# A DLRM tower on one core: gathers gated by one-hots, four PSUM banks for a tile's products, five late gathers, turns moved

## The chip, the cores and the metric

The kernel runs on one core of one Trainium2 chip. Its time is the device time of one execution in microseconds, as a median over runs. The engines are TensorE (PE, and PEld for its weight loads), VectorE (DVE), ScalarE (ACT), GpSimd (POOL) and the sync engine (SP), which here only issues DMAs.

## The reference

Twenty-seven embedding tables of 128 columns each are looked up for 512 samples. For each sample all 27 vectors are multiplied with each other, and the 351 products of two different features, with 16 dense values behind them, go through three layers. Everything is float32.

```
e = stack([tbl_f[ids[:, f]] for f in range(27)], axis=1)        # 512 x 27 x 128
z = einsum('bfd,bgd->bfg', e, e)[:, tril_i, tril_j]             # 512 x 351
h = concatenate([z, dense_ctx], axis=1)                         # 512 x 367
h = maximum(h @ W_top1 + b_top1, 0)                             # 512
h = maximum(h @ W_top2 + b_top2, 0)                             # 256
y = h @ W_top3                                                  # 512 x 1
```

## The kernel before, in words

The instructions of each engine are written out by hand, in the order in which they run; semaphores order the engines among each other.

*Lookups.* Thirteen small tables (1000 rows, the last 1250) are looked up by matmuls. A table lies in SBUF as 8 chunks of 128 rows (the last has 10). ACT rounds a table to `high` (L626), DVE subtracts that from the table to get `low` (L495, two inputs in SBUF), and DVE compares the table's row of ids with the chunk's row numbers to make a one-hot of 128 x 512 for each chunk (L514), 7 of a table's 8; ACT makes the last in two steps (L644, L649). PE multiplies `high` and `low` of a chunk with its one-hot, two matmuls of 512 columns (L281, L283), into one of two banks `ps_l`. ACT copies the finished table's result to `ET` (L655). The ring of one-hots has ten places, `low` has two, `high` three. SP issues row f and table f as the ring frees up (L184 to L193). At the start SP issues the ids, the two halves of table 0, waits for the first half, and then issues row 1, table 1, row 2, table 2; ACT's queue issues row 0.

*Gathers and turns.* The other fourteen tables are gathered by POOL with indirect DMAs (L257), 14 for each of the four tiles of 128 samples, 56 in all, numbered n = 0 to 55; they land in `X`, which holds two tiles. The 14 features of a tile come in four groups of 4, 4, 4 and 2. PE transposes a group (`turn(n)`, L298, n = 0 to 15, four for each tile) into one of two banks `ps_x`, and ACT copies it to `ET` (L660; DVE does so for turns 12 and 14, L521). Gathers 9 to 43 wait for a count of finished chunks, the later ones for a count of finished quarters of products.

*Products.* A tile's products are made in four quarters of 16 pairs of samples, each 16 matmuls of 54 columns (L319; the profile counts 32 instructions of them). Quarter e goes to bank `ps_g[e % 2]`; DVE evicts the even ones (L528 to L531), ACT the odd ones (L667 to L670), three copies each. When a tile's four quarters are evicted, DVE transposes them to rows (`lay`, L540), DVE and ACT pack the 351 products (`pack`, L547, L676), PE transposes these (`turn_z`, L338) and ACT copies that to `ZT` (L681). A quarter waits until its bank is evicted:

```
if e >= 2 and e % 2 == 0:
    pe.wait_ge(g_dve, e)
if e >= 2 and e % 2 == 1:
    pe.wait_ge(g_act, e - 1)
```

*Layers.* The samples go through the three layers in parts of 256, 128 and 128 (L354, L371, L384). The first part is placed between tile 2's and tile 3's products on PE, with turns 12 to 15 between its layers. The first two parts use the banks `ps_l`, the third `ps_x`.

*Order on PE around the change.* look_up(0) to look_up(12), with turn(0) to turn(7) between them (the last, turn(7), behind look_up(12)); three fills; products of tile 0; turns 8 and 9; products of tile 1; turn_z(0); turns 10 and 11; two quarters of tile 2; turn_z(1); the other two quarters; the first part's layers. ACT's copies stand in an order that answers to it. PSUM has eight banks: two `ps_l`, one `ps_z`, one for the fills, two `ps_x`, two `ps_g`.

Of the kernel before, what the change touches and what calls it, by code (L numbers as in the profile page):

```python
# [14 lines left out]
P = 128  # L15
DMA = 16
# [46 lines left out]
CHUNKS_BEFORE = {n: min(CHUNK_AT[N_LOOK], 5 * n // 2 - 20) for n in range(9, 44)}  # L63
QUARTERS_BEFORE = {n: min(8, n - 43) for n in range(44, TILES * N_GATHER)}
# [22 lines left out]
def build(nc, dense_ctx, ids_rows, ids_look, looked, tables, W_top1, b_top1, W_top2, b_top2, W_top3, y):  # L87
# [12 lines left out]
    with ExitStack() as ctx:  # L100
        def sb(name, shape, dt=F32):
            return ctx.enter_context(nc.sbuf_tensor(name, shape, dt))
# [31 lines left out]
        y_sb = sb("y_sb", [1, batch])  # L134

        ps_l = [ps(f"ps_l{i}", [P, 512]) for i in range(2)]
        ps_z = ps("ps_z", [P, 512])
        ps_fill = ps("ps_fill", [P, P])
        ps_x = [ps(f"ps_x{i}", [P, 4, P]) for i in range(2)]
        ps_g = [ps(f"ps_g{i}", [P, 512]) for i in range(2)]  # L140

# [39 lines left out]
        def _(sp):  # L181
# [29 lines left out]

            sp.dma_start(ids_all[:, :, :], ids_rows.rearrange("(t p) f -> p t f", t=TILES)).then_inc(ids_in, DMA)
            for h in range(2):
                sp.dma_start(half(tbl[:, 0, :], h), half(looked[0], h)).then_inc(half_in[h], DMA)

            sp.wait_ge(half_in[0], DMA)
            load_row(1)
            load_table(1)
# [18 lines left out]
        @block.gpsimd  # L237
        def _(pool):
            pool.memset(ident[:, :], 0.0).then_inc(ident_zero, 1)
            pool.iota(vocab_col[:, 0:8], pattern=[[1, 8]], base=0, channel_multiplier=8).then_inc(numbered, 1)  # L240
            pool.iota(vocab_col[:, 8:18], pattern=[[1, 10]], base=0, channel_multiplier=10).then_inc(numbered, 1)
            pool.wait_ge(ident_zero, 1)
            pool.affine_select(out=ident[:, :], in_=ident[:, :], compare_op=ALU.not_equal, fill=1.0,  # L243
                               base=0, pattern=[[-1, P]], channel_multiplier=1).then_inc(ident_ready, 1)
            pool.wait_ge(ids_in, DMA)
            for t in range(TILES):
                at = 0
                for g, group in enumerate(GATHERED):
                    if t >= 2:
                        pool.wait_ge(turned, (t - 2) * GROUPS + g + 1)  # L250
                    for f in group:
                        n = t * N_GATHER + at
                        if n in CHUNKS_BEFORE:
                            pool.wait_ge(chunk_done, CHUNKS_BEFORE[n])
                        if n in QUARTERS_BEFORE:
                            pool.wait_ge(dots, QUARTERS_BEFORE[n])
                        pool.indirect_dma_start(  # L257
                            out=X[:, t % 2, at, :], out_offset=None, in_=tables[f][:, :],
                            in_offset=bass.IndirectOffsetOnAxis(ap=ids_all[:, t, f:f + 1].bitcast(U32), axis=0),
                        ).then_inc(x_in[t % 2][g], DMA)  # L260
                        at += 1

        @block.tensor
        def _(pe):
# [36 lines left out]
            def products(t, r):  # L301

                e = t * QUARTERS + r
# [7 lines left out]
                if e >= 2 and e % 2 == 0:  # L311
                    pe.wait_ge(g_dve, e)
                if e >= 2 and e % 2 == 1:
                    pe.wait_ge(g_act, e - 1)
                for n in range(STEPS):
                    for h in range(2):
                        first = t * P + 64 * h + 2 * (r * STEPS + n)
                        two = ET[:, first:first + 2, :]
                        last = pe.matmul(ps_g[e % 2][64 * h:64 * h + WEIGHTS, n * 2 * SIDE:(n + 1) * 2 * SIDE],  # L319
# [4 lines left out]
            def fill(n):  # L324

                for _ in range(n):
                    pe.matmul(ps_fill[:, :], ident[:, :], ident[:, :], start=True, stop=True)  # L327
# [13 lines left out]
            def first_layer(n):  # L341
# [8 lines left out]
                for m in range(m1):  # L350
                    if n == 1 and m == half1:
                        pe.wait_ge(y_kept, n)
# [47 lines left out]
            look_up(6)  # L400
            look_up(7)
            turn(4)
            look_up(8)
            look_up(9)
            turn(5)
            look_up(10)
            look_up(11)
            turn(6)
            look_up(12)
            turn(7)  # L410
# [5 lines left out]
            turn(8)  # L416
            turn(9)
            products(1, 0)
            products(1, 1)
            products(1, 2)  # L420
            products(1, 3)
            turn_z(0)
            turn(10)
            turn(11)
            products(2, 0)
            products(2, 1)
            turn_z(1)
            products(2, 2)
# [29 lines left out]
        def g_of(t, r):  # L458

            bank = ps_g[r % 2][:, 0:STEPS * 2 * SIDE].rearrange("j (p s i) -> j s i p", s=2, i=SIDE)  # L460
            return G[:, t, :, r * STEPS:(r + 1) * STEPS], bank
# [27 lines left out]
        def _(dve):  # L489
# [86 lines left out]
            make_onehot(0, 0, 2)  # L576
            subtract_first(0)
            make_onehot(0, 2, 4)
            subtract_first(1)
            make_onehot(0, 4, COMPARED[0])  # L580
# [39 lines left out]
        def _(act):  # L620
# [113 lines left out]
            keep_high(9)  # L734
            last_onehot(8)
            keep_looked_up(7)
            keep_high(10)
            keep_turned(4)
            last_onehot(9)
            keep_looked_up(8)  # L740
            keep_high(11)
            last_onehot(10)
            keep_looked_up(9)
            keep_high(12)
            keep_turned(5)
            last_onehot(11)
            keep_looked_up(10)
            last_onehot(12)
            keep_looked_up(11)
            keep_turned(6)  # L750
            keep_looked_up(12)
            keep_turned(7)
# [3 lines left out]
            keep_turned(8)  # L756
            keep_turned(9)
            keep_products(1, 1)
            keep_products(1, 3)
            keep_zt(0)  # L760
            keep_turned(10)
            keep_turned(11)
# [67 lines left out]
```

## Time and profile before

| | |
|---|---|
| median of 3 runs | 117.08 us (116.98 to 117.22) |
| the profiled execution | 116.95 us, its span 115.2 us |
| PE | 105.0 us busy (91%) |
| DVE | 80.1 us (70%) |
| ACT | 66.5 us (58%) |
| POOL | 62.5 us (54%) |

The time of an execution is a little longer than the span, which runs from the first to the last instruction. Matmuls are pipelined: the start of one to the start of the next is what each costs, while its own duration reaches past the start of the next. In a timeline a row is one instruction or several alike in a row: its start and length in us, the engine, the line of the kernel, the operation, the tiles written and read, their shapes, the count, and in brackets how long the engine was idle before and who ended that.

### The profile page before, as it was taken

The numbers are of one execution on the slowest core, as the hardware profiler recorded it, in microseconds if no ns is written. First come the engines' busy times: TensorE is split into PE (matmuls) and PEld (weight loads), VectorE is DVE, ScalarE is ACT, GpSimd is POOL, SyncE is SP. The second block draws the span as 40 slices with busy tenths as digits, with TensorE's granted clock in tenths as the row PEclk, the third lists the DMA queues.
The fourth block names the chain that finished last, engine by engine and source line by source line (L and its number), as shares of the span: only waits on it lengthen the run. The fifth ranks groups of instructions, "written<-read, shape, count | busy, mean of one in ns | idle before, by whom it ended". The sixth has DMA issues, their size and how long they took to land.

```text
span 115.2 us, 2484 instructions
## 1 busy us (share of the span) xinstructions
PE 105.0 (91%) x952; PEld 83.0 (72%) x952; DVE 80.1 (70%) x167; ACT 66.5 (58%) x114; POOL 62.5 (54%) x64
## 2 busy tenths in 40 slices
PE   4899999989999899899899989885999997899993
PEld 4777667657667477577576879774998885899981
DVE  5795999999999999999999234755344513364131
ACT  5253895999629977993886134559344033345210
POOL 3477777777777777786887766747730000000000
PEclk9999999999999999999999999999999999999999
DMA  3799768968797988947111112211110000000000
GB/s 83 218 346 354 271 185 190 307 186 287 229 302 270 321 269 316 304 131 299 50 46 44 47 46 51 54 46 46 51 46 3 0 0 0 6 6 0 0 0 1
DMA packets 8781, 15.57 MB, mean 135 GB/s; under 512 B 3525, under 2 KB 4037, under 8 KB 8770
## 3 DMA queue, kind: packets, MB, share of 16 engines
q1 hardware_dynamic: 6834, 11.49, 29.4%
q0 software_dynamic: 1792, 3.67, 12.3%
q10 hardware_dynamic: 144, 0.26, 0.9%
q8 instruction: 7, 0.11, 0.4%
q14 instruction: 4, 0.03, 0.1%
HBM read 15.42 MB, written 0.00 MB: 134 GB/s over the span
## 4 chain that ended last, share of the span: by engine, by line
PE 73%; DVE 19%; ACT 4%; issue 3%; POOL 1%; POOLq 0%; DVEq 0%
PE ps_l L281 20%; PE ps_l L283 16%; PE ps_g L319 11%; PE ps_l L354 7%; DVE onehot L514 7%; DVE low L495 6%; PE ps_l L371 5%; PE ps_fill L327 4%; PE ps_x L298 3%; PE ps_x L354 2%; PE ps_x L371 2%; PE ps_l L384 1%; PE ps_z L338 1%; DVE early L531 1%; DVE early L528 1%
## 5 line engine op out<-in xcount | busy, mean ns | idle before, releaser
L257 POOL DMA_INDIRECT X<-in_tbl,ids_all x56 | 61.7, 1101 | 21.4 <-issue 12.8
L281 PE MATMUL ps_l<-onehot,high 128*128 128x512 f32 x106 | 44.9, 423 | 2.8 <-DVE onehot L514 2.1
L514 DVE TENSOR_SCALAR onehot<-ids_row,vocab 128x512 fp32r<-128x512 int32 x93 | 42.1, 502 | 1.3
L283 PE MATMUL ps_l<-onehot,low 128*128 128x512 f32 x106 | 42.8, 404 | 0.0
L281 PEld LDWEIGHTS ps_l<-onehot,high 128*128 128x128 f32 x106 | 20.6, 194 | 17.1 <-DVE onehot L514 6.8
L283 PEld LDWEIGHTS ps_l<-onehot,low 128*128 128x128 f32 x106 | 20.7, 196 | 1.6
L319 PE MATMUL ps_g<-ET 128*64 128x54 f32 x512 | 16.8, 224 | 4.0 <-DVE early L531 1.8
L319 PEld LDWEIGHTS ps_g<-ET 128*64 128x64 f32 x512 | 15.7, 138 | 5.5 <-DVE early L531 2.3
L626 ACT CAST high<-early 128x1024 fp32r<-128x1024 f32 (+1 forms) x12 | 12.9, 1074 | 11.2 <-DMA early<-in_tbl 11.0
L655 ACT COPY ET<-ps_l 128x512 f32<-128x512 f32 x13 | 14.4, 1109 | 3.4 <-PE ps_l L283 3.4
L495 DVE TENSOR_TENSOR low<-early,high 128x1024 fp32r<-128x1024 f32 (+1 forms) x12 | 14.9, 1240 | 1.4 <-ACT high L626 1.4
L528 DVE COPY early<-ps_g 128x216 f32<-128x216 f32 x8 | 3.1, 382 | 11.1 <-PE ps_g L319 11.1
L644 ACT ACTIVATE distance<-ids_row,vocab 128x512 f16<-128x512 int32 x13 | 9.3, 718 | 0.0
L660 ACT COPY ET<-ps_x 128x512 f32<-128x512 f32 (+1 forms) x14 | 8.5, 629 | 1.1 <-PE ps_x L298 1.0
L667 ACT COPY early<-ps_g 128x216 f32<-128x216 f32 x8 | 2.7, 341 | 11.0 <-PE ps_g L319 11.0
L649 ACT ACTIVATE onehot<-distance 128x512 fp32r<-128x512 f16 x13 | 8.2, 633 | 0.8 <-PE ps_l L283 0.4
L354 PE MATMUL ps_l<-ZT,w 128*128 128x256 f32 (+3 forms) x48 | 8.4, 331 | 0.0
L298 PE MATMUL ps_x<-ident,X 128*128 128x128 f32 x56 | 8.3, 274 | 0.0
L298 PEld LDWEIGHTS ps_x<-ident,X 128*128 128x128 f32 x56 | 6.7, 141 | 1.6 <-issue 0.4
L354 PEld LDWEIGHTS ps_l<-ZT,w 128*128 128x128 f32 (+1 forms) x48 | 7.2, 190 | 0.7
L540 DVE STREAM_TRANSPOSE early<-early 128x864 f32<-128x864 f32 x4 | 4.3, 1078 | 4.0 <-ACT early L670 1.9
L327 PE MATMUL ps_fill<-ident 128*128 128x128 f32 x28 | 5.4, 364 | 1.5 <-POOL ident L243 1.5
(45 smaller groups left out, 64.8 us busy)
## 6 DMA issues: line engine op xcount, KB each, us to landing
early<-in_tbl SPq DMA_DIRECT2D x11, 512.0 KB, 4.6
ids_row<-in_ids_look SPq DMA_DIRECT2D x12, 256.0 KB, 3.1
w<-in_W_top SPq DMA_DIRECT2D x4, 256.0 KB, 5.1
X<-in_tbl,ids_all POOLq DMA_INDIRECT x56, 3.2
early<-in_tbl SPq DMA_DIRECT2D x1, 640.0 KB, 4.9
early<-in_tbl SPq DMA_DIRECT2D x2, 256.0 KB, 3.5
ids_row<-in_ids_look ACTq DMA_DIRECT2D x1, 256.0 KB, 2.8
w<-in_W_top SPq DMA_DIRECT2D x1, 248.0 KB
```

The lines of the kernel that those rows point to most:

```text
L257: pool.indirect_dma_start(out=X[:, t % 2, at, :], out_offset=None, in_=tables[f][:, :], in_offset=bass.IndirectOffsetOnAxis(ap=ids_all[:, ...
L281: pe.matmul(ps_l[f % 2][:, 0:batch], high[:, f % HIGHS, c, :], onehot[:, at % ONEHOTS, :], start=(c == 0), stop=False)
L283: pe.matmul(ps_l[f % 2][:, 0:batch], low[:, f % RING, c, :], onehot[:, at % ONEHOTS, :], start=False, stop=(c == CHUNKS[f] - 1)).then_inc( ...
L298: last = pe.transpose(ps_x[n % 2][:, x, :], X[:, t % 2, at + x, :], ident[:, :])
L319: last = pe.matmul(ps_g[e % 2][64 * h:64 * h + WEIGHTS, n * 2 * SIDE:(n + 1) * 2 * SIDE], two.rearrange("d s f -> d (s f)"), two[:, :, 1:S ...
L327: pe.matmul(ps_fill[:, :], ident[:, :], ident[:, :], start=True, stop=True)
L354: last = pe.matmul(ps_parts[n][m // half1][:, (m % half1) * w:(m % half1 + 1) * w], w1[0:kn, c, m * P:(m + 1) * P], ZT[0:kn, c, start:end] ...
L495: dve.tensor_tensor(low[:, f % RING, 0:CHUNKS[f], :].rearrange("v c d -> v (c d)"), tbl[:, f % TABLES, 0:CHUNKS[f] * D], high[:, f % HIGHS ...
L514: dve.tensor_scalar(onehot[:, at % ONEHOTS, :], ids_row[:, f % ROWS, :], vocab[:, VOCAB_AT[f] + c:VOCAB_AT[f] + c + 1], None, ALU.is_equal ...
L626: act.copy(high[:, f % HIGHS, 0:CHUNKS[f], :].rearrange("v c d -> v (c d)"), tbl[:, f % TABLES, 0:CHUNKS[f] * D]).then_inc(high_ready, 1)
L644: act.activation(distance[:, :], ids_row[:, f % ROWS, :], ACT.Abs, bias=vocab[:, number:number + 1], scale=-1.0).then_inc(distance_ready, 1)
L655: act.copy(ET[:, :, f], ps_l[f % 2][:, 0:batch]).then_inc(et_l, 1)
```

## The change

Six things change.

- SP issues the first half of table 0, the ids, the second half; it waits for the ids instead of the first half, and issues table 1 before row 1. DVE makes three one-hots of table 0 before it subtracts the first half.
- Gathers 4 to 43 wait for a count of DVE's one-hots, (7n - 18) // 3, in place of finished chunks. Gathers 44 to 46 wait for 97, 100 and 103 finished chunks, 47 to 50 for 2, 4, 6 and 8 quarters, and 51 for 12 quarters, the end of tile 2's products.
- Each of the gathers 52 to 55 stands behind a memset of 128 x 128 on POOL into a buffer that nothing reads.
- The quarters of a tile have four banks, `ps_g` and `ps_l` (tile 3: `ps_g`, `ps_fill`, which is now a whole bank, and `ps_g[0]` again); the waits for evictions change with that, and the first layer gets two.
- Turns move to earlier places on PE: one behind each of look_up(8) to look_up(12) (turns 5 to 9), turn 4 behind look_up(6), turn 10 behind tile 0's products, turn 11 before tile 1's last quarter; turn_z(1) one quarter later.
- ACT's copies of the turns move alike.

```diff
-CHUNKS_BEFORE = {n: min(CHUNK_AT[N_LOOK], 5 * n // 2 - 20) for n in range(9, 44)}
-QUARTERS_BEFORE = {n: min(8, n - 43) for n in range(44, TILES * N_GATHER)}
+ONEHOTS_BEFORE = {n: min(COMPARED_AT[N_LOOK], (7 * n - 18) // 3) for n in range(4, 44)}
+CHUNKS_BEFORE = {n: CHUNK_AT[N_LOOK] - 9 + 3 * (n - 44) for n in range(44, 47)}
+LAYERS_FROM = 51
+QUARTERS_BEFORE = {**{n: 2 * (n - 46) for n in range(47, LAYERS_FROM)}, LAYERS_FROM: 3 * QUARTERS}
...
-        ps_fill = ps("ps_fill", [P, P])
+        ps_fill = ps("ps_fill", [P, 512])
...
+        ps_quarters = [[*ps_g, *ps_l], [*ps_g, *ps_l], [*ps_l, *ps_g], [*ps_g, ps_fill, ps_g[0]]]
...
+            sp.dma_start(half(tbl[:, 0, :], 0), half(looked[0], 0)).then_inc(half_in[0], DMA)
             sp.dma_start(ids_all[:, :, :], ids_rows.rearrange("(t p) f -> p t f", t=TILES)).then_inc(ids_in, DMA)
-            for h in range(2):
-                sp.dma_start(half(tbl[:, 0, :], h), half(looked[0], h)).then_inc(half_in[h], DMA)
-
-            sp.wait_ge(half_in[0], DMA)
+            sp.dma_start(half(tbl[:, 0, :], 1), half(looked[0], 1)).then_inc(half_in[1], DMA)
+
+            sp.wait_ge(ids_in, DMA)
+            load_table(1)
             load_row(1)
-            load_table(1)
...
+                        if n in ONEHOTS_BEFORE:
+                            pool.wait_ge(onehot_ready, ONEHOTS_BEFORE[n])
...
+                        if n > LAYERS_FROM:
+
+                            pool.memset(space[:, n - LAYERS_FROM - 1, :], 0.0)
...
-                if e >= 2 and e % 2 == 0:
-                    pe.wait_ge(g_dve, e)
-                if e >= 2 and e % 2 == 1:
-                    pe.wait_ge(g_act, e - 1)
+                if t == 1 and r % 2 == 0:
+                    pe.wait_ge(g_dve, r + 2)
+                if t == 1 and r % 2 == 1:
+                    pe.wait_ge(g_act, r + 1)
+                if t >= 2 and r == 0:
+                    pe.wait_ge(g_dve, QUARTERS * t)
+                if t >= 2 and r == 1:
+                    pe.wait_ge(g_act, QUARTERS * t)
+                if t == 3 and r == 3:
+                    pe.wait_ge(g_dve, QUARTERS * t + 2)
...
+                    if n == 0 and m == 0:
+                        pe.wait_ge(g_dve, 2 * QUARTERS + 2)
+                    if n == 0 and m == half1:
+                        pe.wait_ge(g_act, 2 * QUARTERS + 2)
...
             look_up(6)
+            turn(4)
             look_up(7)
-            turn(4)
             look_up(8)
+            turn(5)
             look_up(9)
-            turn(5)
+            turn(6)
             look_up(10)
+            turn(7)
             look_up(11)
-            turn(6)
+            turn(8)
             look_up(12)
-            turn(7)
+            turn(9)
             fill(3)
...
-            turn(8)
-            turn(9)
+            turn(10)
             products(1, 0)
             products(1, 1)
             products(1, 2)
+            turn(11)
             products(1, 3)
             turn_z(0)
-            turn(10)
-            turn(11)
             products(2, 0)
             products(2, 1)
+            products(2, 2)
             turn_z(1)
-            products(2, 2)
             products(2, 3)
...
-            make_onehot(0, 0, 2)
+            make_onehot(0, 0, 3)
             subtract_first(0)
-            make_onehot(0, 2, 4)
             subtract_first(1)
-            make_onehot(0, 4, COMPARED[0])
+            make_onehot(0, 3, COMPARED[0])
```

## Rows read from the trace of the kernel before

**Rows 1.** The page: the memory's rate in 40 slices, and the chain by engine.
```profile
GB/s 83 218 346 354 271 185 190 307 186 287 229 302 270 321 269 316 304 131 299 50 46 44 47 46 51 54 46 46 51 46 3 0 0 0 6 6 0 0 0 1
...
PE 73%; DVE 19%; ACT 4%; issue 3%; POOL 1%; POOLq 0%; DVEq 0%
```

**Rows 2.** Busy time by stage: the lookups; PE, PEld, DVE, ACT, POOL, clock, DMA.
```profile
9.80:64.20 54.40, 52.29 (x225) 36.61 (x225) 53.07 (x98) 41.97 (x54) 43.13 (x38) 1.00 0.70 224
```

**Rows 3.** Timeline of DVE: table 0's last one-hots and two subtractions.
```profile
7.15 1.27 DVE L514 TENSOR_SCALAR onehot<-ids_row,vocab 128x512 fp32r<-128x512 int32 x3
9.83 1.23 DVE L495 TENSOR_TENSOR low<-early,high 128x1024 fp32r<-128x1024 f32 x1 [1.40 <-ACT high L626]
...
18.72 1.22 DVE L495 TENSOR_TENSOR low<-early,high 128x1024 fp32r<-128x1024 f32 x1
```

**Rows 4.** Timeline of PE in the lookups: a turn and the next tables' first matmuls.
```profile
51.05 0.60 PE L298 MATMUL ps_x<-ident,X 128*128 128x128 f32 x4
51.62 0.47 PE L281 MATMUL ps_l<-onehot,high 128*128 128x512 f32 x1
...
56.06 0.47 PE L281 MATMUL ps_l<-onehot,high 128*128 128x512 f32 x1 [0.45 <-DVE onehot L514]
```

**Rows 5.** Timeline of PE in the products and the first layers.
```profile
66.83 2.08 PE L319 MATMUL ps_g<-ET 128*64 128x54 f32 x64 [0.24 <-ACT ET L655]
69.29 2.08 PE L319 MATMUL ps_g<-ET 128*64 128x54 f32 x64 [0.38 <-DVE early L531]
71.30 1.09 PE L298 MATMUL ps_x<-ident,X 128*128 128x128 f32 x8
...
75.39 2.25 PE L319 MATMUL ps_g<-ET 128*64 128x54 f32 x64 [1.00 <-DVE early L531]
...
80.16 2.08 PE L319 MATMUL ps_g<-ET 128*64 128x54 f32 x64 [1.39 <-ACT ET L660]
...
82.65 2.08 PE L319 MATMUL ps_g<-ET 128*64 128x54 f32 x64
84.66 5.46 PE L354 MATMUL ps_l<-ZT,w 128*128 128x256 f32 x24
...
95.66 0.87 PE L298 MATMUL ps_x<-ident,X 128*128 128x128 f32 x6
...
99.58 2.08 PE L319 MATMUL ps_g<-ET 128*64 128x54 f32 x64 [0.38 <-DVE early L531]
```

**Rows 6.** Timeline of all engines at the start: table 1's DMA and its rounding.
```profile
4.86 0.43 SPq L193 DMA_DIRECT2D early<-in_tbl  x1
...
8.75 1.04 ACT L626 CAST high<-early 128x1024 fp32r<-128x1024 f32 x1 [1.31 <-DMA early<-in_tbl]
```

**Rows 7.** Timeline of POOL: a memset, and gathers 0, 9, 11 and 44.
```profile
0.74 0.20 POOL L239 MEMSET ident<- 128x128 f32 x1 [0.29 <-POOLq L790]
...
4.05 1.10 POOL L257 DMA_INDIRECT X<-in_tbl,ids_all  x1 [2.61 <-DMA ids_all<-in_ids]
...
16.63 0.98 POOL L257 DMA_INDIRECT X<-in_tbl,ids_all  x1 [0.30 <-issue]
...
19.23 1.52 POOL L257 DMA_INDIRECT X<-in_tbl,ids_all  x1 [0.30 <-issue]
...
68.26 0.94 POOL L257 DMA_INDIRECT X<-in_tbl,ids_all  x1 [0.77 <-PE ps_g L319]
```

**Rows 8.** Timeline of DVE, 15.5 to 16.5 us: table 2's first two one-hots.
```profile
15.54 1.03 DVE L514 TENSOR_SCALAR onehot<-ids_row,vocab 128x512 fp32r<-128x512 int32 x2
```

**Rows 9.** The chain of waits in order of time, tile 0's evictions, layout and on.
```profile
68.02 0.39 DVE early L528
...
71.41 0.35 ACT early L667
...
72.57 1.09 DVE early L540
...
74.13 0.39 DVE early L528
```

More of the change, by code:

```diff
@@ L134, in build @@
         y_sb = sb("y_sb", [1, batch])
+        space = sb("space", [P, TILES * N_GATHER - LAYERS_FROM - 1, P])
         ps_l = [ps(f"ps_l{i}", [P, 512]) for i in range(2)]
         ps_z = ps("ps_z", [P, 512])
-        ps_fill = ps("ps_fill", [P, P])
+        ps_fill = ps("ps_fill", [P, 512])
         ps_x = [ps(f"ps_x{i}", [P, 4, P]) for i in range(2)]
         ps_g = [ps(f"ps_g{i}", [P, 512]) for i in range(2)]
+        ps_quarters = [[*ps_g, *ps_l], [*ps_g, *ps_l], [*ps_l, *ps_g], [*ps_g, ps_fill, ps_g[0]]]
         ps_parts = [ps_l, ps_l, [bank[:, :, :].rearrange("p a b -> p (a b)") for bank in ps_x]]
@@ L301, in products @@
             def products(t, r):
-                e = t * QUARTERS + r
                 if r == 0:
@@ L318, in products @@
                         two = ET[:, first:first + 2, :]
-                        last = pe.matmul(ps_g[e % 2][64 * h:64 * h + WEIGHTS, n * 2 * SIDE:(n + 1) * 2 * SIDE],
+                        last = pe.matmul(ps_quarters[t][r][64 * h:64 * h + WEIGHTS, n * 2 * SIDE:(n + 1) * 2 * SIDE],
                                          two.rearrange("d s f -> d (s f)"), two[:, :, 1:SIDE + 1],
@@ L326, in fill @@
                 for _ in range(n):
-                    pe.matmul(ps_fill[:, :], ident[:, :], ident[:, :], start=True, stop=True)
+                    pe.matmul(ps_fill[:, 0:P], ident[:, :], ident[:, :], start=True, stop=True)
             def turn_z(t):
@@ L458, in g_of @@
         def g_of(t, r):
-            bank = ps_g[r % 2][:, 0:STEPS * 2 * SIDE].rearrange("j (p s i) -> j s i p", s=2, i=SIDE)
+            bank = ps_quarters[t][r][:, 0:STEPS * 2 * SIDE].rearrange("j (p s i) -> j s i p", s=2, i=SIDE)
             return G[:, t, :, r * STEPS:(r + 1) * STEPS], bank
@@ L734, in _ @@
             keep_high(9)
+            keep_turned(4)
             last_onehot(8)
@@ L737, in _ @@
             keep_high(10)
-            keep_turned(4)
             last_onehot(9)
@@ L741, in _ @@
             keep_high(11)
+            keep_turned(5)
             last_onehot(10)
@@ L744, in _ @@
             keep_high(12)
-            keep_turned(5)
+            keep_turned(6)
             last_onehot(11)
             keep_looked_up(10)
+            keep_turned(7)
             last_onehot(12)
             keep_looked_up(11)
-            keep_turned(6)
+            keep_turned(8)
             keep_looked_up(12)
-            keep_turned(7)
+            keep_turned(9)
             keep_products(0, 1)
@@ L755, in _ @@
             pack(0)
-            keep_turned(8)
-            keep_turned(9)
+            keep_turned(10)
             keep_products(1, 1)
+            keep_turned(11)
             keep_products(1, 3)
             keep_zt(0)
-            keep_turned(10)
-            keep_turned(11)
             pack(1)
```

## The prediction

> **What bounds the kernel now.** I read the page's chain first [rows 1]: PE ends last for 73% of the span, DVE for 19%. That is a mean over stages with different limits, so next came the busy time by stage and the timelines by engine.
>
> In the lookups VectorE is the limit: 53.07 us busy in 54.40 [rows 2], a subtraction every (18.72 - 9.83) / 2 = 4.44 us [rows 3] with seven one-hots between and no idle note on them. PE needs less: after a table and its turn (at 51.05) the next table starts at 51.62, and after a table without a turn PE waits 0.45 us for a one-hot, at 56.06 [rows 4]. The turn's four transposes take about 0.11 us each to issue, to 51.49, so a turn fits between two tables with 0.13 us to spare.
>
> In the products (66.83 to 84.66, 17.83 us) PE is the limit, and it waits three times: 0.38 us for DVE's eviction of an earlier quarter, 1.00 for the same, 1.39 for ACT's copy of a turn [rows 5]. From 84.66 on comes a chain of layers on PE, with one more wait for an eviction (0.38 at 99.58).
>
> At the start VectorE idles 1.40 us until table 1 is rounded [rows 3]; ACT before it idles 1.31 us for that table's DMA, issued at 4.86 [rows 6].
>
> **The change part by part.** All sums are against the profiled execution, 116.95 us (span 115.2); the median of the runs is 117.08, 0.13 above it.
>
> *Start.* SP now issues table 1 once the ids have landed, not once half a table has, and ahead of row 1. The ids are second on its queue, about 0.45 us later than before, when gather 0 could start at 4.05 [rows 7]; so they land near 4.3 to 4.4, and table 1 is issued near 4.45 instead of 4.86. Row 1's 256 KB no longer lie ahead of it: at the 346 to 354 GB/s of the page's third and fourth slices [rows 1] 0.7 us. Of the 1.1 us I take 0.8, since the first half table, row 0 and the ids now crowd each other: table 1 lands at about 7.9, its subtraction starts at 9.05 instead of 9.83. Bounds: 0 (the crowding eats it all) and 1.4 (VectorE's whole idle time). What is late next: VectorE's one-hots of table 0, which end at 7.15 + 1.27 = 8.42 and hardly move, as the second half table still arrives third. POOL's first gather goes 0.4 us later, and all behind it in its queue; their first users, turns 0 and 1, could hold PE for up to 1 us. VectorE doesn't wait for that (it may lead PE by ten one-hots), and PE wins it back in the 0.45 us after a table without a turn and the 0.13 of each other. The 0.8 stays in the sum.
>
> *Gathers gated by one-hots.* There are three gates for seven one-hots, after the 1st, 3rd and 5th of a table. A gather takes 0.94 us undisturbed (68.26) and the next can start 0.30 later. One that starts inside a subtraction (at 19.23, the subtraction from 18.72) takes 1.52 us [rows 3, 7]. The second one-hot after the subtraction is late then: the two at 15.54 take 1.03 us [rows 8], while three in table 0 take 1.27, 0.40 apart, so two would take 0.88. That is 0.15 us in each of 12 tables, 1.8 us of VectorE.
>
> Would the gates end it? The gate of the gather at 16.63 is the 15th one-hot, the first of table 2, which starts at 15.54 and lasts 0.49. POOL reacts some 0.25 us later (it starts at 68.26 on a quarter whose copy VectorE starts at 68.02 [rows 7, 9]). The gate therefore opens at 15.54 + 0.75, but POOL got there at + 1.09, not being ready sooner. The third gate of the table opens near + 2.7; its gather starts at 19.23, + 3.69. No gate holds anything, and with gathers that start later still, none will. Even from a start at + 0.75 the third gather would come at 0.75 + 2 x 1.25 = 3.25, inside the subtraction at + 3.18 (18.72). Three gathers with one delay is the rhythm into which POOL falls again. Value 0. Bounds: 1.8 us gained, if no gather meets a subtraction; lost 3.6 us, if the 24 others too cost 0.15 each, and more if they hold VectorE for longer (rival below).
>
> The Trainium skill ("SBUF — State Buffer", on ports and contention) says that of VectorE and GpSimd whichever starts first holds their shared port pair for its whole instruction, and that the other fully blocks. By that, gathers placed among one-hots would hold VectorE 0.94 us each and the change would lose. The trace differs in size: the gather at 16.63 ran beside one-hots and ended after 0.98 us [rows 7], and VectorE's period held. By the rows the sum has 0 here.
>
> *Turns moved.* Turns 8 and 9 go into the lookups, and each of the last five tables has a turn behind it: 0.44 us of PE in the 0.57 from 51.05 to 51.62. ACT gets two more copies of 0.6 to 0.7 us there; it idles 12.4 of the stage's 54.4 us [rows 2]. Cost 0; were VectorE's period below 4.30 us, PE would be the limit. Turn 9 and the fills behind it end before ACT's copy of the last lookup, on which the products wait, so these start at 66.83 - 0.8 = 66.0. Their stage loses eight transposes, 1.0 us (71.30, with its drain 1.09).
>
> *Four banks.* A tile's quarters need no eviction between them. The waits go: 0.38 + 1.00 + 1.39 idle, and twice 0.2 us in which PE only drains (a pair of quarters lasts 2.08 us, but the work behind the pair at 82.65 starts after 2.01, of which 0.12 is the change of kind): 3.2 us. Turn 11 now splits tile 1's quarters, + 0.1. The stage: 17.83 - 3.2 - 1.0 + 0.1 = 13.7, a gain of 4.1 us.
>
> What is late next: tile 2's first quarter waits for all of DVE's tile 1. From the stage's start, a quarter is 0.94 us and its result shows 0.23 later. Tile 0's last ends at 4.0; ACT evicts it in 1.1 (71.41 to the layout at 72.57), DVE lays out and packs in 1.56 (to 74.13), and needs 1.23 for each of two evictions (74.13 to 75.35, PE's start at 75.39) [rows 5, 9]: 5.15, 6.7, 7.95, 9.2. PE gets there after 8 quarters, turns 10 and 11 (0.65), turn_z(0) (0.45) and changes of kind: 9.2. It is a draw, so 0 to 0.3 us of wait. For a tile PE has 4.5 us of work, DVE 2 x 1.23 + 1.56 = 4.0, ACT about as much; both keep up, barely. Bounds: 4.2 us gained, or 2.4 if half of the waits come back.
>
> *Tile 3.* Its third quarter gets a bank of its own, the 0.38 us at 99.58 and the drain go. The last layout, for which turn_z(3) waits, comes as much earlier: 0.5 us.
>
> *Last gathers, paused.* Gather 51 waits for quarter 12, the end of the products. Four more follow, each behind a memset (0.20 us at 0.74 [rows 7]): 0.94 + 0.30 + 0.2 and a little = 1.5 us apart, bounds 1.25 and 2. Gather 55 then starts 6.4 us after the first layer begins, and lands some 3 us later, at 9.4. Turns 14 and 15 come at 95.66 - 84.66 = 11.0 us and just after [rows 5]. Cost 0, with a cover of 2 us, which is gone at 2.0 us between gathers. In the old place they stretched nothing that I can see in the products, so nothing is won.
>
> Sum: 0.8 + 0 + 0 + 4.1 + 0.5 + 0 = 5.4. 116.95 - 5.4 = 111.55; as a median 111.7 us.
>
> **Rivals.**
> - *The gates work*: no gather meets a subtraction, VectorE's period falls by 0.15. PE's 0.13 allows nearly all of it: 1.6 us more, 110.1. Against it: three gathers and their gaps need 3.75 us, and from the first gate to the subtraction there are 2.4.
> - *Evictions become the bound*: half of the old waits return, 1.7 us, 113.4. For it: the draw at 9.2. Against it: 4.0 of work against 4.5.
> - *Slower than before: gathers hold VectorE.* Place: the one-hots of tables 1 to 12, 36 gathers. If each holds it for x, 36x - 1.8 is lost against 5.4 won, so it is slower from x = 0.20 us. At half a gather, 0.45, the time is 111.7 + 14.4 = 126. For it: the 0.15 us that one in three costs now. Against it: the other two cost nothing visible. The skill's rule above is its strong form, which the trace contradicts.
> - *The pause is too long*: at 2.5 us between gathers turn 15 comes 2 us late, 113.7. Against it: the memset's 0.20.
>
> **How the numbers follow.** Forecast 0.60 (its own range, from the bounds of the start and the draw, 111.0 to 112.6); gates work 0.11; evictions bind 0.15; pause too long 0.06; gathers hold VectorE 0.08. The range 109.9 to 113.5 leaves out the last, part of the fourth, and the far ends. About 0.2%, 0.23 us, is what a measurement can tell from no change; no case but a mix lies there: faster 0.90, same 0.02, slower 0.08.
>
> **What would show it.** Right: the first subtraction of table 1 near 9.05; a period still of 4.43 us, with one gather of 1.5 us in each table; products from 66.0 to about 79.8 with no idle PE over 0.3 us; no wait for X at turn 15. Wrong: another period, PE waiting for DVE at tile 2's first quarter for over 0.5 us, or POOL idle before gated gathers in the lookups.

## The result, and the profile after

The changed kernel takes 112.04 us (median of 9 runs, 111.53 to 112.46) against 116.99 (10 runs, 116.83 to 117.22): a ratio of 0.9575, 95% interval 0.9555 to 0.9596. The forecast was 111.7. The profiled execution took 111.7 (span 109.9), 5.25 us less than the profiled 116.95 of before.

The page: the memory's rate by slice and the chain, as in [rows 1]. PE's share falls from 73% to 65%, and the DMAs at the start are now on the chain.
```profile
GB/s 67 239 294 320 347 89 302 251 210 356 219 271 309 239 306 312 216 301 252 184 37 34 48 48 57 60 64 49 54 27 48 48 0 6 6 0 0 0 0 1
PE 65%; DVE 21%; DMA 6%; issue 4%; ACT 1%; SPq 0%; DVEq 0%
```

The timeline of all engines at the start, for [rows 6]. Table 1 is issued 0.33 us earlier and rounded 0.63 earlier.
```profile
4.53 0.33 SPq L199 DMA_DIRECT2D early<-in_tbl  x1
...
8.12 1.04 ACT L647 CAST high<-early 128x1024 fp32r<-128x1024 f32 x1 [1.08 <-DMA early<-in_tbl]
```

The timeline of DVE, for [rows 3, 9]. Table 1's subtraction comes at 9.20 instead of 9.83; two later ones are 22.50 - 18.07 = 4.43 us apart, as before. The lower rows are the evictions of tile 0 and tile 1 in the products.
```profile
4.45 1.28 DVE L536 TENSOR_SCALAR onehot<-ids_row,vocab 128x512 fp32r<-128x512 int32 x3 [0.88 <-DMA ids_row<-in_ids_look]
...
9.20 1.22 DVE L517 TENSOR_TENSOR low<-early,high 128x1024 fp32r<-128x1024 f32 x1 [0.68 <-ACT high L647]
...
18.07 1.22 DVE L517 TENSOR_TENSOR low<-early,high 128x1024 fp32r<-128x1024 f32 x1
19.32 3.26 DVE L536 TENSOR_SCALAR onehot<-ids_row,vocab 128x512 fp32r<-128x512 int32 x7
22.50 1.22 DVE L517 TENSOR_TENSOR low<-early,high 128x1024 fp32r<-128x1024 f32 x1
...
57.96 1.49 DVE L517 TENSOR_TENSOR low<-early,high 128x1280 fp32r<-128x1280 f32 x1
...
71.31 1.08 DVE L562 STREAM_TRANSPOSE early<-early 128x864 f32<-128x864 f32 x1 [0.88 <-ACT early L691]
...
72.88 0.38 DVE L550 COPY early<-ps_g 128x216 f32<-128x216 f32 x1
...
74.94 0.39 DVE L553 COPY early<-ps_l 32x216 f32<-32x216 f32 x1
```

The timeline of PE from the products on, for [rows 5]. No row of the products carries an idle note; the first layer (L376) starts at 79.98 instead of 84.66, turns 14 and 15 (90.98) wait for no gather, and tile 3's third quarter (94.35) has its own bank and waits for nothing, where at 99.58 in [rows 5] it waited 0.38 us.
```profile
66.17 2.08 PE L336 MATMUL ps_g<-ET 128*64 128x54 f32 x64
68.07 2.04 PE L336 MATMUL ps_l<-ET 128*64 128x54 f32 x64
...
75.49 2.08 PE L336 MATMUL ps_l<-ET 128*64 128x54 f32 x64
...
78.90 1.14 PE L336 MATMUL ps_g<-ET 128*64 128x54 f32 x32
79.98 5.46 PE L376 MATMUL ps_l<-ZT,w 128*128 128x256 f32 x24
...
90.98 0.87 PE L309 MATMUL ps_x<-ident,X 128*128 128x128 f32 x6
92.44 2.08 PE L336 MATMUL ps_g<-ET 128*64 128x54 f32 x64 [0.58 <-DVE ET L543]
...
94.35 1.10 PE L336 MATMUL ps_fill<-ET 128*64 128x54 f32 x32
...
96.32 2.94 PE L376 MATMUL ps_l<-ZT,w 128*128 128x128 f32 x24
```

The timeline of POOL, for [rows 7]: the rhythm of the lookups (one gather of 1.53 us, two of about 1.0), and the first two of the five last gathers with the memset that parts them.
```profile
17.26 1.01 POOL L268 DMA_INDIRECT X<-in_tbl,ids_all  x1 [0.30 <-issue]
18.57 1.53 POOL L268 DMA_INDIRECT X<-in_tbl,ids_all  x1 [0.30 <-issue]
20.41 0.98 POOL L268 DMA_INDIRECT X<-in_tbl,ids_all  x1 [0.30 <-DVE onehot L536]
...
80.33 0.94 POOL L268 DMA_INDIRECT X<-in_tbl,ids_all  x1 [2.25 <-PE ps_g L336]
81.27 0.22 POOL L267 MEMSET space<- 128x128 f32 x1
81.66 0.95 POOL L268 DMA_INDIRECT X<-in_tbl,ids_all  x1 [0.16 <-issue]
```

Where the 5.25 us came from, read as distances between the same marks of both traces (up to 0.02 is rounding): products' start 66.83 to 66.17, 0.66; their length 17.83 to 13.81, 4.02; from tile 3's first quarter to the layer behind it 4.47 to 3.88, 0.59. The lookups, from table 1's subtraction to table 12's, take 48.76 instead of 48.77, and the layers from there to tile 3's products 12.46 in both.

### The profile page after: what moved, and what is told of

Read it like the earlier page. It is cut to its first block, busy times and chain, and to the rows that moved or that the text cites. A ratio compares the mean times of both kernels' runs of the same rounds, so it can differ in the third digit from the quotient of the medians.

```text
span 109.9 us, 2487 instructions
## 1 busy us (share of the span) xinstructions
PE 103.5 (94%) x952; PEld 83.5 (76%) x952; DVE 80.0 (73%) x167; ACT 67.1 (61%) x114; POOL 64.6 (59%) x68
## 4 chain that ended last, share of the span: by engine, by line
PE 65%; DVE 21%; DMA 6%; issue 4%; ACT 1%; SPq 0%; DVEq 0%
PE ps_l L292 14%; PE ps_l L294 12%; DVE onehot L536 11%; DVE low L517 9%; PE ps_g L336 8%; PE ps_l L376 8%; PE ps_l L336 5%; PE ps_l L393 5%; PE ps_x L309 4%; DMA early<-in_tbl 3%; DMA ids_all<-in_ids 3%; PE ps_x L376 2%; PE ps_x L393 2%; PE ps_z L355 2%; PE ps_l L406 1%
## 5 line engine op out<-in xcount | busy, mean ns | idle before, releaser
L268 POOL DMA_INDIRECT X<-in_tbl,ids_all x56 | 62.8, 1122 | 21.5 <-issue 12.2
L292 PE MATMUL ps_l<-onehot,high 128*128 128x512 f32 x106 | 44.4, 419 | 2.3 <-DVE onehot L536 1.2
L292 PEld LDWEIGHTS ps_l<-onehot,high 128*128 128x128 f32 x106 | 20.5, 194 | 13.8 <-DVE onehot L536 5.1
L336 PE MATMUL ps_g<-ET 128*64 128x54 f32 x288 | 9.6, 223 | 0.6 <-DVE ET L543 0.6
L336 PEld LDWEIGHTS ps_g<-ET 128*64 128x64 f32 x288 | 8.9, 138 | 1.4 <-DVE ET L543 0.8
L309 PE MATMUL ps_x<-ident,X 128*128 128x128 f32 x56 | 8.8, 276 | 0.0
L376 PE MATMUL ps_l<-ZT,w 128*128 128x256 f32 (+3 forms) x48 | 8.4, 331 | 0.0
L376 PEld LDWEIGHTS ps_l<-ZT,w 128*128 128x128 f32 (+1 forms) x48 | 7.2, 190 | 0.7
L336 PE MATMUL ps_l<-ET 128*64 128x54 f32 x192 | 6.4, 223 | 0.0
L336 PEld LDWEIGHTS ps_l<-ET 128*64 128x64 f32 x192 | 5.9, 138 | 0.3 <-issue 0.3
```

Source lines behind the costliest of these rows:

```text
L268: pool.indirect_dma_start(out=X[:, t % 2, at, :], out_offset=None, in_=tables[f][:, :], in_offset=bass.IndirectOffsetOnAxis(ap=ids_all[:, ...
L292: pe.matmul(ps_l[f % 2][:, 0:batch], high[:, f % HIGHS, c, :], onehot[:, at % ONEHOTS, :], start=(c == 0), stop=False)
L309: last = pe.transpose(ps_x[n % 2][:, x, :], X[:, t % 2, at + x, :], ident[:, :])
L336: last = pe.matmul(ps_quarters[t][r][64 * h:64 * h + WEIGHTS, n * 2 * SIDE:(n + 1) * 2 * SIDE], two.rearrange("d s f -> d (s f)"), two[:, ...
L376: last = pe.matmul(ps_parts[n][m // half1][:, (m % half1) * w:(m % half1 + 1) * w], w1[0:kn, c, m * P:(m + 1) * P], ZT[0:kn, c, start:end] ...
```

## The experiments

The same marks for all kernels, from the DVE and PE timelines of one profiled execution each (us); the median and the ratio to the kernel before are from the timed runs.

| kernel | first subtraction | lookups | products | tile 3 | median | ratio (interval) |
|---|---|---|---|---|---|---|
| before | 9.83 | 48.77 | 17.83 | 4.47 | 116.99 | 1 |
| after | 9.20 | 48.76 | 13.81 | 3.88 | 112.04 | 0.9575 (0.9555 to 0.9596) |
| banks only | 10.65 | 48.76 | 16.03 | 3.87 | 115.11 | 0.9814 (0.9770 to 0.9859) |
| turns only | 9.92 | 48.77 | 17.95 | 4.47 | 117.31 | 1.0003 (0.9986 to 1.0020) |
| start only | 9.44 | 48.78 | 17.82 | 4.46 | 116.45 | 0.9938 (0.9917 to 0.9960) |
| no pause | 9.49 | 49.54 | 13.81 | 3.87 | 112.38 | 0.9568 (0.9524 to 0.9612) |
| old gates | 9.68 | 48.78 | 14.02 | 3.87 | 112.30 | 0.9562 (0.9536 to 0.9588) |
| third plain | 9.21 | 48.77 | 13.81 | 4.15 | 112.16 | 0.9560 (0.9535 to 0.9586) |
| plain later | 9.24 | 49.00 | 13.81 | 4.15 | 112.30 | 0.9582 (0.9561 to 0.9603) |
| ids first | 9.22 | 49.49 | 14.04 | 3.88 | 112.32 | 0.9566 (0.9539 to 0.9592) |
| no wait | 8.85 | 48.75 | 14.04 | 4.10 | 111.58 | 0.9508 (0.9478 to 0.9537) |
| pause first | 9.19 | 48.88 | 13.81 | 4.14 | 112.03 | 0.9560 (0.9540 to 0.9580) |
| both | 8.72 | 48.85 | 13.81 | 3.88 | 111.55 | 0.9521 (0.9497 to 0.9544) |
| one pause | 8.54 | 53.54 | 14.49 | 3.87 | 117.74 | 1.0020 (0.9990 to 1.0051) |

The marks of one execution spread. With the old start the first subtraction comes at 9.83, 9.92 and 10.65; with the changed one, in the seven kernels that have it as it is, at 9.19 to 9.68. With the new banks tile 3 takes 3.87 or 3.88 in seven kernels and 4.10 to 4.15 in four.

**Four banks alone**, in the kernel before (the waits for evictions change with them: a quarter of tile 1 waits for the same quarter of tile 0, four back and no longer two).
```diff
-        ps_fill = ps("ps_fill", [P, P])
+        ps_fill = ps("ps_fill", [P, 512])
...
+        ps_quarters = [[*ps_g, *ps_l], [*ps_g, *ps_l], [*ps_l, *ps_g], [*ps_g, ps_fill, ps_g[0]]]
...
-                if e >= 2 and e % 2 == 0:
-                    pe.wait_ge(g_dve, e)
...
+                if t >= 2 and r == 0:
+                    pe.wait_ge(g_dve, QUARTERS * t)
```


> The kernel before with only the four banks for a tile's quarters (and the waits that go with them); order of turns, gates and start as before. My theory: inside a tile the waits for evictions go, but tile 2's first quarter still waits for ACT's copy of turn 11, which stands behind turn 10 and the evictions of tile 1; worked through with the evictions of 1.1 us (ACT) and 1.2 us (DVE), PE reaches the first layer 1.7 us earlier, and tile 3 gives 0.6 more: 114.7 us. Rival, the parts add up as my sum had them (3.2 us of waits in the products and 0.6 in tile 3): 113.2 us.

Measured: 115.11. Two of the three waits of [rows 5] are gone, the third is not. The timeline of PE in the products:
```profile
72.52 2.08 PE L325 MATMUL ps_g<-ET 128*64 128x54 f32 x64
...
76.78 0.82 PE L299 MATMUL ps_x<-ident,X 128*128 128x128 f32 x6
79.16 2.08 PE L325 MATMUL ps_l<-ET 128*64 128x54 f32 x64 [1.56 <-ACT ET L670]
```
PE arrives earlier at the copy of the last turn before tile 2, so that wait grows from 1.39 to 1.56.

**Turns alone**, in the kernel before (PE's and ACT's order, as in the change).
```diff
             look_up(9)
-            turn(5)
+            turn(6)
...
+            turn(10)
...
+            turn(11)
...
-            turn(10)
-            turn(11)
```


> The kernel before with only the moved turns (PE's and ACT's order of the kernel after); two banks, gates and start as before. My theory: with two banks the chain of evictions, layout and pack on DVE and ACT sets the pace of the products whatever PE has to do between, so taking eight transposes out gives nothing: 117.0 us, within 0.3, and longer waits for evictions in the products. Rival, the parts add up (1.0 us of transposes, and the 1.4 us wait for ACT's copy of turn 11): 114.6 us.

Measured: 117.31, no change. The wait for ACT is gone, and the waits for evictions have grown by more. PE in the products:
```profile
69.38 2.08 PE L319 MATMUL ps_g<-ET 128*64 128x54 f32 x64 [0.38 <-DVE early L531]
...
75.54 1.14 PE L319 MATMUL ps_g<-ET 128*64 128x54 f32 x32 [1.49 <-DVE early L531]
...
82.25 1.14 PE L319 MATMUL ps_g<-ET 128*64 128x54 f32 x32 [1.64 <-DVE early L531]
```
With two banks the evictions set the pace, and work taken from between them comes back as waiting: 3.51 us here against 2.77 in [rows 5]. So the banks give 1.80 us of the stage, the turns -0.12, both 4.02 (in the change, which has the new gates and the pause as well; "no pause" and "old gates" below take 13.81 and 14.02 without them).

**Start alone**, in the kernel before.
```diff
+            sp.dma_start(half(tbl[:, 0, :], 0), half(looked[0], 0)).then_inc(half_in[0], DMA)
...
-            sp.wait_ge(half_in[0], DMA)
...
+            sp.wait_ge(ids_in, DMA)
+            load_table(1)
             load_row(1)
-            load_table(1)
...
-            make_onehot(0, 0, 2)
+            make_onehot(0, 0, 3)
```


> The kernel before with only the changed start (half table, ids, half table; table 1 before row 1; three one-hots first). My theory: VectorE's first subtraction of table 1 moves from 9.83 to about 9.2 us and everything behind it by the same: 116.35 us. Rival: PE, which starts later and is at half its speed then, has no time to win back what it lost, and the gain ends as a wait: 117.0 us.

Measured: 116.45, 0.73 us below the 117.18 of before beside it. The start's term is its own. (The mark of the profiled execution moved by 0.39 only, within its spread.)

**No pause** between the last gathers, nor the wait for the products' end.
```diff
-QUARTERS_BEFORE = {**{n: 2 * (n - 46) for n in range(47, LAYERS_FROM)}, LAYERS_FROM: 3 * QUARTERS}
+QUARTERS_BEFORE = {n: 2 * (n - 46) for n in range(47, LAYERS_FROM)}
...
-                        if n > LAYERS_FROM:
-                            pool.memset(space[:, n - LAYERS_FROM - 1, :], 0.0)
```


> The kernel after without the memsets and without gather 51's wait for quarter 12, so that the last five gathers run at POOL's pace from about 78 us on. My theory: they land early either way and disturb nobody: 112.0 us, within 0.3. Rival, gathers beside the products disturb DVE and ACT, whose chain is at its limit there: slower by 0.5 us or more, with a wait on PE before the first layer.

Measured: 112.38, not to be told from the change. The gathers run through the products 1.25 us apart, and the stage takes the same 13.81.

**Old gates**: the gathers wait for the matmuls of the lookups again.
```diff
-ONEHOTS_BEFORE = {n: min(COMPARED_AT[N_LOOK], (7 * n - 18) // 3) for n in range(4, 44)}
+ONEHOTS_BEFORE = {}
...
```


> The kernel after with the gates of the kernel before for gathers 9 to 43 (counts of finished chunks in place of VectorE's one-hots). My theory: neither gate holds a gather, POOL is late by itself: 112.0 us, within 0.3, and still one gather of 1.5 us and one late one-hot in each table. Rival, the gates of the change keep gathers off worse places: slower by 1 us or more.

Measured: 112.30, no difference, and the rhythm in the lookups is the same to 0.01 us (lookups 48.78).

**Third plain**: are the 0.15 us per table from the gather that begins inside the subtraction? Eight of these are plain DMAs of SP (they fetch a table's first 128 rows, so this kernel leaves that part of the gathering out).
```diff
...
+PLAIN = range(6, 28, 3)
+ONEHOTS_BEFORE = {n: min(COMPARED_AT[N_LOOK], 7 * ((n - 1) // 3) + 2 * ((n - 1) % 3) + 1) for n in range(4, 41)}
...
+                if n in PLAIN:
...
+                    sp.dma_start(X[:, t, at, :], tables[sum(GATHERED, [])[at]][0:P, :]).then_inc(x_plain[t][g], DMA)
```


> The kernel after, but gathers 6, 9, ... 27, the eight that begin inside a subtraction, are replaced by plain DMAs of 64 KB that SP issues (they fetch a table's first 128 rows, so that part of the gathering is left out); the two others of each table are gated by the 1st and 3rd one-hot. My theory: a gather that begins in a subtraction reads its ids late and then meets VectorE's second one-hot, 0.15 us; without it a table takes VectorE 4.28 us instead of 4.43 in eight tables, of which PE's own 4.3 us lets 0.9 to 1.2 us through: 111.0 us. Rival, the late one-hot comes from the subtraction itself or its semaphore and not from the gather: 112.0 us.

Measured: 112.16, and the theory falls. In the eight tables no gather starts inside a subtraction (timeline of POOL):
```profile
20.09 0.95 POOL L279 DMA_INDIRECT X<-in_tbl,ids_all  x1 [2.20 <-DVE onehot L550]
21.34 0.98 POOL L279 DMA_INDIRECT X<-in_tbl,ids_all  x1 [0.30 <-DVE onehot L550]
```
The timeline of DVE all the same has the period of 4.43 us. One of the seven one-hots lasts 0.63 us instead of 0.48, as in the change; it is now the fourth, not the second.
```profile
18.09 1.22 DVE L531 TENSOR_TENSOR low<-early,high 128x1024 fp32r<-128x1024 f32 x1
...
20.66 0.63 DVE L550 TENSOR_SCALAR onehot<-ids_row,vocab 128x512 fp32r<-128x512 int32 x1
...
22.52 1.22 DVE L531 TENSOR_TENSOR low<-early,high 128x1024 fp32r<-128x1024 f32 x1
```

**Plain later**: the same, with every gate one one-hot later.
```diff
-... 2 * ((n - 1) % 3) + 1)
+... 2 * ((n - 1) % 3) + 2)
```


> The kernel with eight plain DMAs in place of the gathers 6, 9, ... 27 (that part of the gathering is left out), its other gathers gated one one-hot later (the 2nd and 4th of a table). There the late one-hot had stayed, but moved from the 2nd to the 4th place of the table, 0.56 us behind the start of the table's first gather (2.01 and 2.57 us from the subtraction's start), and in one table, where the gather started at 2.52, to the 5th place at 3.09: again 0.57. New theory: an undisturbed gather needs the port shared with VectorE for some 0.15 us about 0.5 us after its start, and VectorE loses 0.15 if a one-hot would start just then. Gated by the 2nd one-hot the gather starts at 2.40, so 2.97 falls into VectorE's own wait behind the 4th one-hot (2.97 to 3.09): a table takes 4.28 us, no late one-hot in about seven tables, 111.2 us. Rival, one late one-hot for each table whatever the place (a cost of the subtraction, paid later): 4.43 us and 112.1 us.

Measured: 112.30. The late one-hot is the fifth now; the period stays at 4.43. The theory of the place falls too.

**Pause first**: VectorE's first wait for its own one-hots stands behind the first instead of the second.
```diff
-                make_onehot(f, 0, 2)
-                dve.wait_ge(onehot_ready, COMPARED_AT[f] + 2)
-                make_onehot(f, 2, 4)
+                make_onehot(f, 0, 1)
+                dve.wait_ge(onehot_ready, COMPARED_AT[f] + 1)
+                make_onehot(f, 1, 4)
```


> The kernel after, all work and gathers as they are, but VectorE's first wait for itself in a table stands behind the 1st one-hot instead of the 2nd. Theory of the place: the gather that is held up by the subtraction uses the port 0.43 us after the subtraction's end, where the 2nd one-hot starts; behind the wait that starts 0.11 us later and loses 0.03 instead of 0.15. A table takes 4.30 us instead of 4.43, twelve tables 1.5 us, PE needs 4.1 and follows: 110.6 us. Rival, one late one-hot for each table whatever the place: 112.0 us.

Measured: 112.03. No gather lasts 1.5 us any more (1.15, 1.23, 1.15), yet one one-hot is late, the fifth, and the period is 4.44 to 4.46. One gather still starts inside each subtraction, 0.80 us into it, and the late one-hot is one in which another gather ends (timelines of POOL and DVE):
```profile
18.89 1.23 POOL L268 DMA_INDIRECT X<-in_tbl,ids_all  x1 [0.30 <-issue]
20.43 1.15 POOL L268 DMA_INDIRECT X<-in_tbl,ids_all  x1 [0.30 <-DVE onehot L536]
...
21.19 0.64 DVE L536 TENSOR_SCALAR onehot<-ids_row,vocab 128x512 fp32r<-128x512 int32 x1
```

**Ids first**: the start's old order (ids, the halves, SP's wait for a half), with table 1 ahead of row 1 and VectorE's new order kept.
```diff
...
-            sp.wait_ge(ids_in, DMA)
+            sp.wait_ge(half_in[0], DMA)
```


> The kernel after with the first DMAs in the order of before (ids, the two halves; SP waits for the first half), but table 1 still ahead of row 1. My theory: what the start gives comes from table 1 being ahead of row 1 and not from the new order; row 0 then lands at 3.5 us again, PE starts at 5.9 instead of 6.4, the subtraction of table 1 begins at 9.1 to 9.3: 112.0 us, within 0.3. Rival, the earlier first half table is what counts: 112.4 or more.

Measured: 112.32, the first subtraction at 9.22. So the new order of SP's first DMAs and its wait for the ids add nothing that these runs can tell ("old gates", with the change's start, has 112.30). The gain is left to table 1 ahead of row 1; that VectorE makes three one-hots first was not tried apart.

**No wait**: SP issues table 1 at once.
```diff
-            sp.wait_ge(ids_in, DMA)
```


> The kernel after without SP's wait for the ids ahead of table 1, so that table 1 is issued at about 2.2 us instead of 4.5. My theory: the start is limited by the landing of table 1 (VectorE idles 0.7 us there); it would now find table 1 ready when its own one-hots of table 0 end, at about 8.5: 111.4 us. Rival, the transfers crowd each other, so that table 0's second half and the ids land later and VectorE's one-hots with them: 112.0 or more.

Measured: 111.58, faster than the change. The timeline of all engines:
```profile
2.19 0.43 SPq L199 DMA_DIRECT2D early<-in_tbl  x1
...
4.87 1.28 DVE L535 TENSOR_SCALAR onehot<-ids_row,vocab 128x512 fp32r<-128x512 int32 x3 [1.30 <-DMA ids_row<-in_ids_look]
...
7.60 1.05 ACT L646 CAST high<-early 128x1024 fp32r<-128x1024 f32 x1 [0.19 <-DMA early<-in_tbl]
...
8.56 2.32 POOL L267 DMA_INDIRECT X<-in_tbl,ids_all  x1 [0.30 <-issue]
8.85 1.22 DVE L516 TENSOR_TENSOR low<-early,high 128x1024 fp32r<-128x1024 f32 x1
```
VectorE no longer idles before the subtraction; it starts later on row 0 instead (4.87 against 4.45), which is what is late next.

**Both** (no wait, pause first).


> The kernel after with both: VectorE's first wait behind the 1st one-hot, and no wait of SP for the ids ahead of table 1. The gains lie in different stages and should add: 0.5 and 1.5 us, 110.1 us. Rival of the place: 111.5 us, the start alone.

Measured: 111.55, 0.48 below the 112.03 of "pause first": the wait is worth that. Against "no wait" (111.58) the place of the pause is worth nothing.

**One pause**: no wait, and of VectorE's two pauses in a table only one, behind the first one-hot (the edit against "both").
```diff
-                make_onehot(f, 1, 4)
-                dve.wait_ge(onehot_ready, COMPARED_AT[f] + 4)
-                make_onehot(f, 4, COMPARED[f])
+                make_onehot(f, 1, COMPARED[f])
```


> The same as the last, with VectorE's second wait for itself taken out (it orders nothing, it only pauses VectorE), so that six one-hots run without a pause. If no gather meets a start there, a table takes 4.18 us, 109.0 us; PE's 4.1 us are then the next limit. By the theory of the place the table's second gather, which starts 2.34 us after the subtraction's start and needs the port at 2.85 to 3.0, meets the 5th one-hot at 2.97: 0.1 to 0.15 lost, 4.3 us, no better than 110.1 us.

Measured: 117.74, both theories missed. VectorE did get faster: seven one-hots take 3.01 us instead of 3.26, without a late one, and a table 16.90 - 12.73 = 4.17. DVE's timeline:
```profile
12.73 1.21 DVE L516 TENSOR_TENSOR low<-early,high 128x1024 fp32r<-128x1024 f32 x1
13.97 3.01 DVE L535 TENSOR_SCALAR onehot<-ids_row,vocab 128x512 fp32r<-128x512 int32 x7
16.90 1.21 DVE L516 TENSOR_TENSOR low<-early,high 128x1024 fp32r<-128x1024 f32 x1
```
But POOL's timeline shows that only two gathers fit into a table now, not three. One that starts 0.3 us ahead of a subtraction (12.43 against 12.73) lasts 2.32 us, the next 1.24. With their gaps, 2.32 + 0.30 + 1.24 + 0.30 = 4.16 us, these two fill the table:
```profile
12.43 2.32 POOL L267 DMA_INDIRECT X<-in_tbl,ids_all  x1 [0.30 <-DVE onehot L535]
15.06 1.24 POOL L267 DMA_INDIRECT X<-in_tbl,ids_all  x1 [0.30 <-DVE onehot L535]
```
It is not a pause that lets the long gather end. It ends 0.81 us behind the subtraction's end (14.75 against 13.94), and so does the gather of 1.53 us in the change (20.10 against 19.29), where the first pause comes only behind the second one-hot, at 20.35. In "no wait", with both pauses, one gather lasts 2.32 us as well (8.56, above). In all 14 traces 148 gathers that start between 0.29 us before a subtraction and 0.99 us into it end 0.81 to 0.83 us behind its end, wherever the pauses stand; five that start there end inside it, four of them where VectorE had been idle before. A gather that starts 0.65 us ahead, as in "both", ends inside the subtraction after 1.15 us. So the second pause seems to have kept the third gather of a table out of the subtraction's way by making the table longer; this is argued, and no run makes it longer in another way.

POOL falls behind, until a turn on PE has no rows. PE's timeline:
```profile
42.26 1.12 PE L308 MATMUL ps_x<-ident,X 128*128 128x128 f32 x4 [3.84 <-DMA X<-in_tbl,ids_all]
...
44.03 0.63 PE L291 MATMUL ps_l<-onehot,high 128*128 128x512 f32 x1
44.46 0.63 PE L293 MATMUL ps_l<-onehot,low 128*128 128x512 f32 x1
```
PE's waits for rows are 7.0 us in all here, and VectorE waits behind PE.

The Trainium skill ("SBUF — State Buffer", SBUF: two separate sides) says that a VectorE operation with two inputs in SBUF and a GpSimd operation that reads SBUF exclude each other from the port pair that they share: whichever starts first has it for its whole instruction, and the other is blocked. The trace agrees for a gather that starts inside a subtraction, with 1.53 us instead of the 0.94 in the layers of the change. It differs for one that starts 0.3 us ahead: this gather waits all the same (2.32 us), and the subtraction is as short as ever (1.21).

## Why the prediction was right

*Start: 0.8 forecast, 0.66 measured (0.73 alone).* The marks spread by as much (below the table), so the agreement is a rough one. The subtraction came at 9.20, not at 9.05. Table 1 was issued at 4.53 (forecast 4.45), and it was rounded from 8.12 (forecast 7.9). I gave credit to two things; "ids first" shows no gain from one of them, the earlier issue, and leaves the gain to the other, that row 1 no longer lies ahead. I said that table 0's one-hots hardly move; in fact row 0 landed later and the first three began at 4.45 instead of 3.62. The 0.68 us of idle time before the subtraction still covered that.

*Gates: 0 forecast, 0 measured* (period 4.43, POOL's 0.30 between gathers unchanged, "old gates" the same). The zero stood on the right rows: POOL is never ready before a gate opens. But the explanation beside it was wrong. I took the late one-hot for the price of a gather that starts inside a subtraction, and made a rival of 1.6 us out of its going. "Third plain" took that gather away, and one one-hot per table was late just the same. By these runs this rival had no ground: keeping gathers off the subtraction moves the late one-hot and doesn't end it (what goes with it is under "Left open").

*Products: 13.7 us forecast, 13.81 measured.* The draw at tile 2's first quarter went as reckoned: DVE's layout at 71.31 - 66.17 = 5.14 us from the stage's start (forecast 5.15), the evictions from 6.71 (6.7) to 9.16 (9.2), PE there at 9.32 (9.2), without a wait. It stays a draw: in "old gates", "ids first" and "no wait" the stage takes 14.02 to 14.04, and in the last two the trace notes 0.15 us of PE's wait for DVE just there. That the change's own trace has no wait is luck within the 0 to 0.3 us that I allowed. What was wrong is the form of the sum, 3.2 for waits and 1.0 for transposes, as if each could be had alone. "Banks only" left the wait for ACT, which I had credited to the banks though it is for a turn's copy: it goes only when turn 11 is moved. "Turns only" gave nothing. The sum holds for the pair alone, because together they leave PE nothing to wait for: its work is 13.8 us, and that is the stage.

*Tile 3: 0.5 forecast, 0.59 measured* (0.32 to 0.37 in the four kernels with 4.10 to 4.15). *Pause: 0 forecast, 0 measured*; gathers 80.33, 81.66, ... came 1.33 apart rather than 1.5, and gather 55 at 85.69, 5.3 us before the turns that need it.

*The sum*: 5.4 forecast, 5.25 measured from profile to profile. I took the median to lie 0.13 above the profiled execution, as before; it lies 0.34 above.

*The rivals.* The evictions don't bind (13.81 us of work in 13.81), the pause isn't too long, and gathers don't hold VectorE for a gather's length: the lookups are 48.76 us long. What the traces show of the Trainium skill's rule is on the other side: the gathers wait for VectorE's subtractions, and VectorE for no gather's length.

*Left open.* What delays one one-hot in each table by 0.15 us. The traces show what goes with it: in the lookups from table 1 on, each of the 161 one-hots of 0.60 us and more in all 14 traces is one in which a gather ends, 0.35 to 0.41 us after the one-hot's start. One in which a gather ends sooner, at 0.08 to 0.27 us, lasts 0.52 us at most. The change's late one-hot (timeline of DVE) is the one in which the gather of 18.57 + 1.53 = 20.10 ends:
```profile
19.72 0.63 DVE L536 TENSOR_SCALAR onehot<-ids_row,vocab 128x512 fp32r<-128x512 int32 x1
```
In "third plain" it is the gather that ends at 20.09 + 0.95 = 21.04, in "pause first" that of 20.43 + 1.15 = 21.58, each 0.38 or 0.39 us into the late one-hot. Moving gates or pauses changes which gather ends so. Whether the gather's end delays the one-hot, or a third thing sets both, isn't shown, and no run was made with no gathers at all. The table of "one pause" shown above, in which no gather ends so, is 4.43 - 4.17 = 0.26 us shorter than one of the change: the second pause's 0.11 and this 0.15.

## What to carry to other kernels

When an engine waits for two things in turn, take the gain of a change from the work left for it in the whole stage, not from a sum of the waits: a single cure lets the other wait grow (1.39 to 1.56, and 2.77 to 3.51 in all). A wait that an engine makes for itself can keep another engine in step with it: see where the other's work falls before the wait is taken out. And in the DMA queue at the start both order and moment counted: table 1 ahead of row 1 gave about 0.7 us, its issue at 2.19 instead of 4.53 another 0.5.

## What was not expected of the hardware

- VectorE's subtraction (two inputs in SBUF) holds back POOL's indirect gathers, and is not held back by them: a gather held by one of 128x1024 ends 0.81 to 0.83 us behind its end and so takes up to 2.33 us instead of 0.94, even where it started first, while that subtraction stays at 1.21 to 1.23 us. Among one-hots alone a gather takes 0.94 to 1.28 us.
- After PE's 3.84 us without work in "one pause", it ran at half speed: matmuls 0.43 us apart from 43.60 to 47.87 instead of 0.23. The windows of that kernel (PE, PEld, DVE, ACT, POOL busy; then the granted clock, DMA share, GB/s) show a granted clock of 0.50, the 1.2 GHz level, and later 1.00, the 2.4 GHz level.
```profile
42.30:47.80 5.50, 5.50 (x15) 4.51 (x16) 2.09 (x5) 1.31 (x2) 4.28 (x5) 0.50 0.49 168
50.00:60.00 10.00, 10.00 (x50) 8.24 (x49) 9.79 (x19) 9.35 (x13) 8.42 (x6) 1.00 0.59 206
```
- When a table lands varies in the lookups. A table issued at 36.30 in the change is rounded from 42.07; in "ids first", issued at 36.33, from 44.10 (ACT's timelines, below), which cost VectorE 0.41 us; "no pause" had the same there, 0.69. These are the two lookups of 49.5 us in the table, and the code of these tables is that of the change. It may be what spreads the changed kernel's runs over 0.9 us; only profiled executions show it.
```profile
42.07 1.05 ACT L647 CAST high<-early 128x1024 fp32r<-128x1024 f32 x1 [2.33 <-DMA early<-in_tbl]
...
44.10 1.05 ACT L647 CAST high<-early 128x1024 fp32r<-128x1024 f32 x1 [3.38 <-DMA early<-in_tbl]
```
